# Entering graphs: adjacency and identity side by side in one f32r product, and a reordered prologue with late fused weights

### Which function is being tuned?

```python
x = layernorm(x + L0(x, adj, W1, b1, W2, b2, fusion_w))
A = (adj != 0)
h = x
for l in range(5):
    m   = h @ weight[l]
    agg = einsum('bij,bid->bjd', A, m)
    gi, gh = agg @ w_ih.T + b_ih, h @ w_hh.T + b_hh
    r, z = sigmoid(i_r + h_r), sigmoid(i_z + h_z)
    n = tanh(i_n + r * h_n)
    h = (1 - z) * n + z * h
out = layernorm(x + h * mask)
```

### What does the change do?

Adjacency patterns now go to an f32r tile `an` whose 65th block is the identity (the raw adjacency lands in `raw` first). The rows of a visit that enters are split into two f32r halves in `er`: the high half by a copy on VectorE or ScalarE, the low half on GpSimd. Eight f32r matmuls of 256 columns then give sums and transposed state together in a pair of PSUM banks. This holds for the twelve visits of chunks 1 to 3; the first four enter as before. ScalarE copies the high half of the sums of such a visit ahead of the window's tanh; its state is read from PSUM in the next window. TensorE waits for these reads before it writes the banks again.

```diff
+            def enter_and_aggregate(k):
+                visit = ALL_WINDOWS[k].enter
+                for q in range(SB):
+                    b = visit * SB + q
+                    moving = an[:, b:B + 1:B - b, :]
+                    MM(both[:, q], er[:, visit % 2, 0, q, :], moving, start=True, stop=False)
+                    last = MM(both[:, q], er[:, visit % 2, 1, q, :], moving, start=False, stop=True)
+                last.then_inc(G_ps, 1)
...
@@ TensorE, window
-                if w.enter is not None and k >= 2:
-                    ...
-                    enter(w.enter, PL)
...
                     pe.wait_ge(glo_ok, 3 if k == 2 else k + 2)
+                    if coming_in(k - 1) is not None:
+                        pe.wait_ge(lo_ok, made(k + 1))
+                        pe.wait_ge(hT_ok, coming_in(k - 1) + 1)
                     if w.enter is not None:
                         pe.wait_ge(a_ok, w.enter - 1)
-                        aggregate(k + 2, PG, entering(w.enter))
+                        pe.wait_ge(elo_ok, w.enter - SLOTS + 1)
+                        ...
+                        enter_and_aggregate(k)
@@ GpSimd, window, ahead of the wait for n_ok
+            def low_rows(k):
+                ...
+                pool.wait_ge(ehi_ok if visit % SLOTS < 2 else ehi_act, half)
+                pool.wait_ge(G_ps, k + 1)
+                nc.gpsimd.tensor_tensor(er[:, visit % 2, 1], xn[:, visit * SB:(visit + 1) * SB, :], er[:, visit % 2, 0],
+                                        ALU.subtract).then_inc(elo_ok, 1)
...
+                if coming_in(w.k) is not None:
+                    low_rows(w.k)
@@ ScalarE, window
+                if coming_in(k - 1) is not None:
+                    high_state(coming_in(k - 1), None)
+                    if coming_in(k - 1) % SLOTS < 2:
+                        high_rows(coming_in(k - 1) + 2)
...
-                if w.enter is not None and k >= 2:
-                    state(w.enter, PL)
-                    high_state(w.enter, PL)
+                if coming_in(k - 1) is not None:
+                    state(coming_in(k - 1), None)
...
+                if coming_in(k) is not None:
+                    aggregated(k + 2, None)
                 act.wait_ge(c_ok, k + 1)
                 nc.scalar.activation(ng[:, p, :], cg[:, p, :], ACT.Tanh, bias=bin_).then_inc(n_ok, 1)
@@ VectorE, window
+                if coming_in(k - 1) is not None:
+                    lo_entering(k + 1)
...
+                if c is not None and w.i == Plan.ROWS:
+                    high_rows(c * SLOTS)
+                    high_rows(c * SLOTS + 1)
...
+                if k in (3, 4, 5):
+                    low_weights(k - 1)
```

```diff
@@ TensorE, prologue
             last.then_inc(prep_t, 1)
+            stay_warm(8, P[5])
             pe.wait_ge(wl_in, 16)
...
+            pe.wait_ge(wit_ok, 1)
+            pe.wait_ge(wlt_ok, 1)
+            fused_weights(0)
+            fused_weights(1)
+            stay_warm(16, P[5])
+            first_adjacency()
             pe.wait_ge(whr_in, 16)
             for i in range(3):
                 last = TR(P[1][:, i * 128:(i + 1) * 128], whr[:, i, :], ident[:])
             last.then_inc(prep_t, 1)
-            pe.wait_ge(wit_ok, 1)
-            pe.wait_ge(wlt_ok, 1)
-            for l in range(4):
-                fused_weights(l)
-            stay_warm(6, P[5])
-            first_adjacency()
             neighbours(0)
...
+            fused_weights(2)
+            fused_weights(3)
             fused_weights(4)
-            stay_warm(8, P[4])
             pe.wait_ge(gathered, ADDS)
@@ first_adjacency
                 turn_adjacency(0, 0)
-                stay_warm(8, P[5])
@@ VectorE, prologue
             degrees(0)
+            scaled_part(TB)
             low_weights(0)
             scaled_part(TA)
-            spread(0)
-            spread(1)
-            scaled_part(TB)
-            spread(2)
-            spread(3)
+            for t in TA:
+                spread(t)
...
-            low_weights(2)
-            second_b1(0)
-            second_b2(0)
             dve.wait_ge(exp_ok, 1)
             ...
-            low_weights(3)
+            second_b1(0)
+            second_b2(0)
             gather(0)
```

More of the change, by code:

```diff
@@ L79 @@
 class Plan:
-    ADJ, Y, HA, HB, SA, SB, OA, OB, GATHER, BACK, REST = 2, 3, 4, 5, 6, 7, 7, 8, 9, 10, (12, 13)
+    Y, HA, HB, SA, SB, OA, OB, GATHER, BACK, REST = 3, 4, 5, 6, 7, 7, 8, 9, 10, (12, 13)
+    ROWS = 17
     DEGREES, POWER, SCALED, SPREAD = 8, 10, 11, 12
@@ L94, in made, with first_window, coming_in @@
 def made(k):
-    return SLOTS + 1 if k == SLOTS - 1 else SLOTS if k == SLOTS else k + 1
-def adjacency_in(c):
-    return Plan.Y if c == 1 else Plan.ADJ
+    return k + 2 if k % PER == SLOTS - 1 else k if k % PER == SLOTS else k + 1
+def first_window(visit):
+    return visit // SLOTS * PER + visit % SLOTS
+def coming_in(k):
+    return ALL_WINDOWS[k].enter if 2 <= k < WINDOWS else None
 def next_chunk(w):
@@ L143, in build @@
         xn = sb("xn", [128, B, D])
-        an = sb("an", [128, B, N])
+        an = sb("an", [128, B + 1, N], f32r)
+        raw = sb("raw", [128, CB, N])
         hT = sb("hT", [128, SLOTS, COLS])
@@ L147, in build @@
         hlo = sb("hlo", [128, SLOTS, COLS], f32r)
-        nat = sb("nat", [128, SLOTS, SB, D])
-        ghi = sb("ghi", [128, SLOTS, COLS], f32r)
-        glo = sb("glo", [128, SLOTS, COLS], f32r)
+        nat = sb("nat", [128, SB, D])
+        er = sb("er", [128, 2, 2, SB, D], f32r)
+        ghi = sb("ghi", [128, 2, COLS], f32r)
+        glo = sb("glo", [128, 2, COLS], f32r)
         rg = sb("rg", [128, 2, COLS])
@@ L204, in build @@
         wit = ng[:, 0, 0:GATES]
+        kept = s2[:].rearrange("p (l q) d -> p l (q d)", l=3)
         st1, ag1 = sb("st1", [128, SLOTS, SB, 6]), sb("ag1", [128, SLOTS, SB, 2])
@@ L209, in build, with by_graph @@
         rs2, nm2 = sb("rs2", [128, SLOTS, SB]), sb("nm2", [128, SLOTS, SB])
-        P = [ctx.enter_context(nc.psum_tensor(f"p{i}", [128, 512], f32)) for i in range(8)]
+        P = [ctx.enter_context(nc.psum_tensor(f"p{i}", [128, 512], f32)) for i in range(5)]
+        PGL = ctx.enter_context(nc.psum_tensor("pgl", [128, 2 * 512], f32))
+        P += [PGL[:, 0:512], PGL[:, 512:1024]]
+        P.append(ctx.enter_context(nc.psum_tensor("p7", [128, 512], f32)))
         PR, PH, PZ, PI, PT, PG, PL, PM = P
-        WF_BANKS = (3, 4, 6, 7, 3)
+        both = PGL[:].rearrange("p (q o n) -> p q o n", q=SB, o=2)
+        SUMS, STATE = both[:, :, 0, :], both[:, :, 1, :]
+        def by_graph(ap):
+            return ap.rearrange("p (q n) -> p q n", q=SB)
+        WF_BANKS = (3, 4, 6, 0, 3)
         ALONE = dict(adj=(P[0], P[2]), y=(P[5], P[4]), ha=(P[0], P[2]), hb=(P[5], P[3]), s=(P[4], P[1], P[0]),
@@ L272, in load_x_rows, with load_half @@
                     eng.dma_start(xt[r0:r0 + n, t, :], src).then_inc(done, 16)
-        def load_half(eng, dst, src, b, done):
-            eng.dma_start(dst[:, b:b + CB // 2, :], src[b:b + CB // 2, :, :].rearrange("b n d -> n b d")).then_inc(done, 16)
+        def load_half(eng, dst, src, b, done, at=None):
+            at = b if at is None else at
+            eng.dma_start(dst[:, at:at + CB // 2, :], src[b:b + CB // 2, :, :].rearrange("b n d -> n b d")).then_inc(done, 16)
         def store_half(eng, half):
@@ L282, in load_chunk, with load_graphs @@
         def load_chunk(eng, c):
-            for dst, src in ((xn, x), (an, adj)):
-                for b in (c * CB, c * CB + CB // 2):
-                    load_half(eng, dst, src, b, xa_in)
+            for b in (c * CB, c * CB + CB // 2):
+                load_half(eng, xn, x, b, xa_in)
+        def load_graphs(eng, c):
+            for at in (0, CB // 2):
+                load_half(eng, raw, adj, c * CB + at, raw_in, at)
         def group_cols(g):
@@ L329, in _ @@
                 load_half(sp, xn, x, h * CB // 2, x0_in[h])
-                load_half(sp, an, adj, h * CB // 2, a0_in[h])
+                load_half(sp, raw, adj, h * CB // 2, a0_in[h])
             sp.wait_ge(y_ps, 2)
             load_x_rows(sp, 1, range(NT), xt_in)
-            for c in range(1, CHUNKS):
-                if c >= 2:
-                    sp.wait_ge(xa_in, 64 * (c - 1))
+            load_chunk(sp, 1)
+            sp.wait_ge(a0_ok, 2)
+            sp.wait_ge(a_ok, 2)
+            load_graphs(sp, 1)
+            for c in range(2, CHUNKS):
+                sp.wait_ge(xa_in, 32 * (c - 1))
                 load_chunk(sp, c)
-                if c >= 2:
-                    load_adj_rows(sp, c, range(NT), ac_in[c])
+                load_adj_rows(sp, c, range(NT), ac_in[c])
             def leave(visit):
@@ L351, in _ @@
                         leave(slot)
+                sp.wait_ge(a_ok, SLOTS * c - 2)
+                load_graphs(sp, c)
             for visit in range(SLOTS, B // SB - 1):
@@ L377, in _ @@
             load_adj_rows(pool, 0, POOL_ADJ, ac_pool_in[0])
```

(121 more changed lines are left out.)

21 lines of the change are left out of this document (7 added, 14 removed).

### What did one profiled run look like?

How to read it: one execution, slowest core, us unless ns; L and a number is a source line. 1 busy time by engine, 2 the same in 40 slices (tenths; PEclk the granted TensorE clock), 3 DMA queues, 4 the chain that set the end, 5 groups by cost and what they waited for, 6 DMA issues and landing times.

```text
span 534.5 us, 8522 instructions
## 1 busy us (share of the span) xinstructions
PE 518.4 (97%) x2991; PEld 443.5 (83%) x2991; DVE 436.2 (82%) x970; ACT 368.5 (69%) x680; POOL 249.3 (47%) x299
## 2 busy tenths in 40 slices
PE   7999999999999999999999999999999999999991
PEld 6888889888888888888888889888888888888871
DVE  4479755899979886789979986778988998787887
ACT  2447665667775767688786676687786678786745
POOL 6658513348542343457642255445543235432334
PEclk9999999999999999999999999999999999999995
DMA  5768610000000010000000000000000000010002
GB/s 136 182 169 223 154 41 11 1 1 0 2 0 1 1 33 21 21 20 21 1 1 1 1 0 21 21 20 21 0 2 0 2 1 20 21 41 0 1 0 79
DMA packets 35578, 17.28 MB, mean 32 GB/s; under 512 B 4321, under 2 KB 35498, under 8 KB 35538
## 3 DMA queue, kind: packets, MB, share of 16 engines
q1 hardware_dynamic: 32233, 14.99, 10.6%
q10 hardware_dynamic: 2665, 1.54, 1.0%
q0 software_dynamic: 640, 0.22, 0.3%
HBM read 12.54 MB, written 4.19 MB: 31 GB/s over the span
## 4 chain that ended last, share of the span: by engine, by line
PE 93%; DVE 3%; ACT 1%; DMA 1%; POOL 1%; ACTq 1%; issue 0%; DVEq 0%
PE p L1251 20%; PE p L1253 20%; PE p L1252 20%; PE p L1245 13%; PE p L1238 8%; PE p L1131 3%; PE p L1105 2%; PE p L1124 1%; PE p L1114 1%; PE p L1049 1%; DMA zg<-in_L_gnn_weight_dram 1%; PE p L1169 1%; PE p L1055 1%; ACTq L267 0%; PE p L1161 0%; DVE st L919 0%
## 5 line engine op out<-in xcount | busy, mean ns | idle before, releaser
L485 POOL TENSOR_TENSOR dg<-hT,ng 128x512 f32<-128x512 f32 x80 | 126.4, 1580 | 256.0 <-ACT ng L701 256.0
L1251 PE MATMUL p<-ghi,wf 128*128 128x512 f32 x240 | 101.1, 421 | 0.0
L1251 PE MATMUL p<-hhi,wh 128*128 128x512 f32 x237 | 99.7, 421 | 0.0
L1253 PE MATMUL p<-ghi,wf 128*128 128x512 f32 x240 | 94.4, 393 | 0.0
L1252 PE MATMUL p<-glo,wf 128*128 128x512 f32 x240 | 93.7, 390 | 0.0
L1253 PE MATMUL p<-hhi,wh 128*128 128x512 f32 x237 | 93.2, 393 | 0.0
L1252 PE MATMUL p<-hlo,wh 128*128 128x512 f32 x237 | 92.4, 390 | 0.0
L1004 DVE SCALAR_TENSOR_TENSOR cg<-p,biasc,rg 128x512 f32<-128x512 f32 x80 | 59.8, 748 | 38.2 <-ACT rg L683 37.1
L683 ACT ACTIVATE rg<-p,gb 128x512 f32<-128x512 f32 x80 | 55.4, 692 | 34.9 <-PE p L1253 29.0
L701 ACT ACTIVATE ng<-cg,biasc 128x512 f32<-128x512 f32 x80 | 57.8, 723 | 23.1 <-DVE cg L1007 22.9
L1245 PEld LDWEIGHTS p<-an,nat 128*128 128x128 f32 x512 | 66.9, 191 | 5.1
(11 more groups left out here) (155 smaller groups left out, 848.8 us busy)
## 6 DMA issues: line engine op xcount, KB each, us to landing
xn<-in_x_dram SPq DMA_DIRECT2D x8, 512.0 KB, 4.9
an<-in_adj_dram SPq DMA_DIRECT2D x8, 512.0 KB, 7.6
out_dram<-xn SPq DMA_DIRECT2D x15, 256.0 KB, 2.3
xt<-in_x_dram SPq DMA_DIRECT2D x16, 50.0 KB
w<-in_L_gnn_W_dram ACTq DMA_DIRECT2D x1, 640.0 KB, 5.6
w<-in_L_gnn_W_dram SPq DMA_DIRECT2D x1, 640.0 KB, 5.9
zg<-in_L_gnn_weight_dram ACTq DMA_DIRECT2D x1, 320.0 KB, 4.1
xt<-in_x_dram SPq DMA_DIRECT2D x8, 36.0 KB
```

The lines of the kernel that those rows point to most:

```text
L485: nc.gpsimd.tensor_tensor(dg[:, w.k % 2, :], hT[:, w.slot, :], ng[:, w.k % 2, :], ALU.subtract).then_inc(d_ok, 1)
L1251: MM(bank[:], w[:, 0, cols], xhi, start=start, stop=False)
L1253: return MM(bank[:], w[:, 1, cols], xhi, start=False, stop=stop)
```

### What were the times without the change?

| what | value |
|---|---|
| median of 3 runs | 534.87 us |
| the profiled execution | 537.68 us, of which the span is 534.5 us |
| PE (matmul) busy | 518.4 us, 97% |
| DVE / ACT / POOL busy | 436.2 / 368.5 / 249.3 us |
| chain that ended last | PE 93%, DVE 3% |
| GpSimd `dg<-hT,ng`, 80 times | mean 1580 ns |
| tanh `ng<-cg`, 80 times | mean 723 ns |

### Faster or slower?

The kernel now needs 0.63% more time.

The kernel with the change takes 538.17 us (median of six runs, 537.96 to 539.23) where the kernel before takes 534.97 us (six runs, 534.04 to 535.93). The ratio is 1.0063, with a 95% interval of 1.0049 to 1.0077: 0.6% slower, and outside the range of the prediction, 528.0 to 536.0 us. The profiled execution took 537.96 us, with a span of 536.1 us.

A forecast was written before the change was run, and what follows sets the result against it. The prediction took TensorE, busy 97% of the span, to bound the windows. From 534.9 us it took 1.5 (windows), 1.2 (prologue passes) and 0.5 (earlier fusion-weight sums), giving about 531.7 us, range 528.0 to 536.0 us.

The forecast's parts named there:

- What eight f32r matmuls of 256 columns cost TensorE: Entering windows: eight matmuls at 0.12 us each, estimated 0.95 us, save 0.3 us in each of twelve windows, 3.6 us in all.
- The loop through GpSimd: Entering windows: sums, high half, tanh, GpSimd's difference and next low half take 5.9 us, making most of 0.3 us a wait.
- ScalarE's state copy, behind the first sigmoid, also ends close to when TensorE wants the banks: Entering windows: a second possible limit on TensorE, the state's copy on ScalarE; no size of its own was given.
- The gain of 1.5 us for the windows: Twelve entering windows: what was expected to arrive of 3.6 us, after TensorE's waits in nine of them.
- The prologue, 1.2 + 0.5 us of gain: Prologue: four fused-weight passes moved behind the first L0 part gain 1.2 us; summing the fusion weights earlier gains 0.5 us.
- The strongest way to end slower, 538.5 us: GpSimd's subtraction, stretched beside VectorE's copies, costs twelve windows 0.4 us each; half the prologue's gain stays; slower overall: chance 0.14.

### Why was the prediction wrong?

The prediction was 531.7 us, 3.2 us below before; measured were 538.17 us, 3.2 us above. The main cause is a new wait of TensorE in the windows in which visits enter one after another (a window is one layer of one visit; 20 of them, numbered 0 to 19, make a chunk). Windows 19, 0 and 1 of each chunk border take 6.27 us in place of 5.91, because the next visit's matmuls may not write their two PSUM banks before ScalarE has copied the state out of them, that copy waits for VectorE's low half, and the low half stands behind the sum of a leaving visit in VectorE's order. With the low half put ahead of that sum and nothing else changed, these windows take 5.80 us and the kernel 533.68 us. These nine windows make 3.3 us of the 4.4 us that the windows lost. Another 0.7 us is, by the trace, the same wait for ScalarE's copy in window 2 (0.23 to 0.26 us at each border), and 0.5 us is window 18.

By the Trainium skill, TensorE: Matmul & The Clock Gate, section "Architectural detail: the array is 16× 32×32, not 1× 128×128", ScalarE and VectorE work their queues in strict order. The traces agree: the low half's input was ready at 163.25 us and it began at 164.83, right behind the leaving sum, which is recorded from 163.79 to 164.92.

- **What eight f32r matmuls of 256 columns cost TensorE: right.** The prediction had 0.95 us for them and 0.3 us less per window. In the timeline of the change they follow one another every 0.12 us and take 1.0 us with the first. The row that the price was taken from has matmuls of 128 columns; that 256 columns would cost the same was assumed, and came out so. Where nothing waits, in the run that moved both VectorE's low half and ScalarE's copy of the state, window 19 takes 5.54 us against 5.91: 0.37 us less.

- **The loop through GpSimd: wrong, as a mechanism.** The prediction reckoned a period of 5.9 us, by sums, high half, tanh, difference and low half of the next rows. GpSimd's two operations took 1.29 us each in these windows, not 1.64, and the low half was ready 1.2 us before TensorE went on. With the low half made for one graph of four the windows stayed at 6.26 to 6.35 us. It is waited for in window 18 alone, which got 0.03 to 0.37 us longer; there the shorter low half took 0.34 and 0.63 us off.

- **"ScalarE's state copy, behind the first sigmoid, also ends close to when TensorE wants the banks": the step that failed.** It named the right operation, but put it behind the first sigmoid alone and gave its wait no size of its own. In the trace the sigmoid had begun at 164.49 and the copy began at 165.54, as it waited for VectorE. The gain of 1.5 us for the windows was in truth a loss of 4.4 us between the first window and the last (481.38 us less 476.97). Nor is the gain there where the copy does stand right behind the sigmoid: with VectorE's low half moved forward the windows take 477.09 us, 0.1 us more than before, as TensorE still waits 0.2 us for the copy in each of the nine, and windows 2 and 18 lose as much as in the change.

- **The prologue, 1.2 + 0.5 us of gain: the sum came out near, for another reason than the one given.** With the prologue's changes alone the kernel takes 534.38 us beside 535.93 for the kernel before, ratio 0.9971 (0.9952 to 0.9990). Of these 1.55 us 0.9 us lies outside the profiled span, in no term of the sum, and 0.65 us inside it. The 1.2 and the 0.5 us were not tried one by one. And the 4.90 us that the prediction started from are no fixed cost. In a second trace of the kernel before the eight passes took 2.75 us and the first window started at 35.94 us, not 38.56; with the new prologue alone it starts at 35.46 us, with the whole change at 35.88. Like for like the reordering is worth 0.1 to 0.5 us up to the first window. What it also brings is steadiness: ten runs of it lie within 0.7 us, 31 runs of the kernel before within 4.5 us. Eight added warming transposes alone narrow the scatter as well (to 1.1 us), but they did not lower the median measurably (ratio 0.9989, 0.9972 to 1.0007).

- **The strongest way to end slower, 538.5 us: the right time by the wrong chain.** It was given as a stretched GpSimd that costs each of twelve windows 0.4 us, with half of the prologue's gain kept; its terms add up to 538.9 us. 0.36 us a window was indeed lost, but in nine windows, and to VectorE's order. That 538.17 us lies so close to it is luck.

The account, from the second trace of the kernel before (534.85 us) to the trace of the change (537.96 us), both with full speed early: 4.5 us more in the windows, 0.1 us less ahead of them, and 1.3 us less between the span and the device's time (3.15 us in the one, 1.86 us in the other). That makes 3.1 us. Why the part outside the span is smaller was not tried. It is 2.65 to 3.28 us in 44 runs of the kernel before, 1.8 to 1.9 us in all four kernels with the new windows and 2.2 us with the new prologue alone. That ScalarE makes the sums' high half ahead of the tanh was not undone by itself either; its share is open.

### What carries over to other kernels?

When two results share a PSUM bank pair, count every reader of both, on every engine, as a condition of the next write, and place each of them in its engine's order before counting the gain: here TensorE saved 0.37 us a window and then waited 0.7 us for a copy, because one VectorE operation of 0.68 us stood behind another one. Moving a read forward is not free either: with the copy put ahead of the first sigmoid the gates waited for it, and the kernel took 539.48 us. And before a prologue's duration enters a sum, look at it in a second trace.

### What did the runs show of the hardware?

- TensorE comes to full speed at a moment that differs between executions. Eight passes of 384 columns in the same prologue took 4.90 us in one trace and 2.75 us in another of the same kernel: 0.61 and 0.34 us for one, a ratio of 1.8, near the 2 that lies between the clock's levels of 1.2 and 2.4 GHz. In both traces the granted clock is recorded as 1.00 from 10 to 15 us, so it is the durations that tell. In both TensorE had made warming transposes from 1.75 us on and had then waited for a transfer, 1.2 us in the slow trace and 0.8 us in the fast one. In the fast one the transposes behind this wait, at 7.67 us, already take 0.66 us for four; in the slow one they take 1.12 us, and full speed shows only behind the eight passes, from about 15 us on (six transposes in 0.82 us). By the Trainium skill, TensorE: Matmul & The Clock Gate, section "What's actually happening", the array's clock is held at half until activity releases it, at a moment that varies from run to run; the two traces agree that it varies.
- GpSimd's `tensor_tensor` of 512 f32 columns took 1.28 us at the least and 1.64 us in the median; in the entering windows of the change it took 1.29 us. What VectorE does beside it may make the difference; no run here isolates it.
- F32r matmuls of 256 columns, each with weights of its own and a moving operand of two separate 128-column blocks, follow one another every 0.12 us, half of the 0.23 us for 512 columns, so their weight loads added nothing that shows.
